# Token lists from one-hot products and row gathers in the experts, in a text and image layer with a mixture of experts

## The edit

`plan` and `combine` go as stages of their own. `dispatch` stores each group's normalized rows to DRAM in the order of the tokens. For each token and choice it forms one-hot rows: VectorE one for the column of the list (tile half of an expert) and GpSimd two for the lane, one of them weighted with the token tile's number and one with the token's lane. TensorE multiplies them and sums over all groups in two PSUM banks, which at the end hold, for every slot, the number of its token. `dispatch` ends with the plan's arithmetic and turns the banks into two lists in SBUF, the source row and the result row of each slot. In `experts` GpSimd copies a tile's entries of the lists and gathers its 256 rows by two indirect transfers; SyncE loads weights only. The combination follows in the block of the experts.

The normalization's last step moves from VectorE to ScalarE, a sum from VectorE to GpSimd, and `dispatch` reads the attention's output in place instead of through copies.

```diff
+                for g in range(GROUPS):
+                    b = g % 2
+                    sp.wait_ge(z_done, 4 * g + 4)
+                    rows = z_d[512 * g:512 * g + 512, :].rearrange("(t p) c -> p t c", p=P)
+                    sp.dma_start(rows[:, :, 0:C], z[b][:, :, :]).then_inc(z_sent[b], 16)
+                    sp.dma_start(rows[:, :, C:2 * P], z[b][:, :, P:C]).then_inc(z_sent[b], 16)
+                    if g + 2 < GROUPS:
+                        keep_rows(g + 2)
+                sp.wait_ge(z_sent[0], 32 * (GROUPS // 2 + 1))
+                sp.wait_ge(z_sent[1], 32 * (GROUPS // 2))
...
+                def total(g):
+                    b = g % 2
+                    pool.wait_ge(hk_in[b], 16 * (g // 2 + 1))
+                    pool.wait_ge(xp_done, 4 * g + 4)
+                    pool.tensor_tensor(h[:, 4 * g:4 * g + 4, :], hk[b][:, :, :], xp[b][:, :, :], ALU.add).then_inc(sum_done, 1)
+
+                def lane_hots(g):
+                    b = g % 2
+                    pool.wait_ge(q_done, g + 1)
+                    pool.wait_ge(prep, 4)
+                    if g > 1:
+                        pool.wait_ge(list_done, g - 1)
+                    for i in range(8):
+                        at = q[b][:, i // 2, i % 2:i % 2 + 1]
+                        pool.tensor_scalar(tile_lane[b][:, i, :], lanes[:, :], at, entry[:, 4 * g + i // 2, i % 2:i % 2 + 1],
+                                           ALU.is_equal, ALU.mult).then_inc(lane_done, 1)
+                        pool.tensor_scalar(row_lane[b][:, i, :], lanes[:, :], at, lane,
+                                           ALU.is_equal, ALU.mult).then_inc(lane_done, 1)
+
+                for g in range(GROUPS):
+                    total(g)
+                    if g > 0:
+                        lane_hots(g - 1)
+                lane_hots(LAST)
...
+                def column_hots(g, part):
+
+                    b = g % 2
+                    dve.wait_ge(place, 4 * g + 4)
+                    if g > 1:
+                        dve.wait_ge(list_done, g - 1)
+                    for i in part:
+                        dve.tensor_scalar(by_expert(hot_col[b][:, i, :])[:, :, 0:width(g)], by_expert(columns[:, :])[:, :, 0:width(g)],
+                                          cf[:, i // 2, i % 2:i % 2 + 1], None, ALU.is_equal).then_inc(col_done, 1)
...
+                def split_slots(g):
+
+                    dve.wait_ge(prod_done, 2 * g + 2)
+                    dve.tensor_reduce(sl[:, :, :], prod[:, :, :, :], AX_X, ALU.add).then_inc(sl_done, 1)
+                    dve.wait_ge(sl_done, g + 1)
+                    if g == LAST:
+                        dve.tensor_tensor(si[:, :, :], sl[:, :, :], pad, ALU.add).then_inc(place, 1)
+                    else:
+                        dve.tensor_copy(si[:, :, :], sl[:, :, :]).then_inc(place, 1)
+                    dve.wait_ge(place, 4 * g + 2)
+                    dve.tensor_scalar(ci[:, :, :], si[:, :, :], 7, None, ALU.arith_shift_right).then_inc(place, 1)
+                    dve.wait_ge(place, 4 * g + 3)
+                    if g > 0:
+                        dve.wait_ge(col_done, 8 * g)
+                    dve.tensor_copy(cf[:, :, :], ci[:, :, :]).then_inc(place, 1)
+                    dve.wait_ge(place, 4 * g + 4)
+                    if g > 1:
+                        dve.wait_ge(lane_done, 16 * (g - 1))
+                    dve.scalar_tensor_tensor(out=q[g % 2][:, :, :], in0=cf[:, :, :], scalar=-float(P), in1=sl[:, :, :],
+                                             op0=ALU.mult, op1=ALU.add).then_inc(q_done, 1)
...
+                for g in range(1, GROUPS):
+                    add(g)
+                    if g > 1:
+                        earlier(g - 1)
+                    statistics(g)
+                    if g > 1:
+                        column_hots(g - 2, range(4))
+                    moments(g)
+                    if g > 1:
+                        column_hots(g - 2, range(4, 6))
+                    variance(g)
+                    if g > 1:
+                        column_hots(g - 2, range(6, 8))
+                    inverse(g)
+                    logit(g - 1)
+                    center(g)
+                    choose(g - 1)
+                    slots(g - 1)
+                    split_slots(g - 1)
+
+                earlier(LAST)
+                logit(LAST)
+                column_hots(LAST - 1, range(8))
+                choose(LAST)
+                dve.tensor_tensor(diff[:, :], v8[:, :, 1], v8[:, :, 0], ALU.subtract).then_inc(diff_done, 1)
+                slots(LAST)
+                split_slots(LAST)
+                earlier(GROUPS)
+                column_hots(LAST, range(8))
...
+                dve.wait_ge(list_done, GROUPS)
+                hole = say(dve.scalar_tensor_tensor(out=empty[:, :], in0=tile_list[:, 0:LIST], scalar=0.5,
+                                                    in1=wide[:, P + LIST:P + 2 * LIST], op0=ALU.is_lt, op1=ALU.mult))
...
+                def enlist(g):
+
+                    b = g % 2
+                    for i in range(8):
+                        pe.wait_ge(col_done, 8 * g + i + 1)
+                        pe.wait_ge(lane_done, 16 * g + 2 * i + 2)
+                        hot = by_expert(hot_col[b][:, i, :])[:, :, 0:width(g)]
+                        final = g == LAST and i == 7
+                        pe.matmul(by_expert(tile_list[:, 0:LIST])[:, :, 0:width(g)], tile_lane[b][:, i, :], hot, start=False, stop=final)
+                        mm = pe.matmul(by_expert(row_list[:, 0:LIST])[:, :, 0:width(g)], row_lane[b][:, i, :], hot, start=False, stop=final)
+                    mm.then_inc(list_done, 1)
...
+                for g in range(GROUPS):
+                    if g + 1 < GROUPS:
+                        project(g + 1)
+                    if g > 1:
+                        enlist(g - 2)
+                    transposes(g)
+                    if g > 0:
+                        count(g - 1)
+                    logits(g)
+                enlist(LAST - 1)
+                count(LAST)
+                pe.wait_ge(seen_done, GROUPS)
+                pe.wait_ge(place, 4 * LAST + 1)
+                pe.matmul(lg_rk[:, 128:128 + EXPERTS], ones[:, :], seen[:, :], start=True, stop=True).then_inc(rank_done, 1)
+                enlist(LAST)
...
                 def load(t):
                     k = t % 3
                     e = sp.value_load(table[0:1, 0, t:t + 1], min_val=0, max_val=EXPERTS - 1)
-                    row = sp.value_load(table[0:1, 1, t:t + 1], min_val=0, max_val=SURPLUS + SLOTS)
-                    if t > 2:
-                        sp.wait_ge(t_done, t - 2)
-                        sp.wait_ge(place_done, t - 2)
-                    rows = queue_d[bass.ds(row, SLOTS), :].rearrange("(t p) c -> p t c", p=P)
-                    sp.dma_start(xr[k][:, :, 0:QUEUED], rows).then_inc(x_in[k], 16)
-                    sp.dma_start(xr[k][:, :, QUEUED:], rows[:, :, 1 + P:QUEUED]).then_inc(x_in[k], 16)
...
+                all_stored(sp)
+                for g in range(GROUPS):
+                    for rows, tiles in spans(g):
+                        sp.dma_start(tiles(first), rows(y_d)).then_inc(got_in[g], 16)
+                        sp.dma_start(tiles(second), rows(y_d, ROWS)).then_inc(got_in[g], 16)
+                for g in range(GROUPS):
+                    sp.wait_ge(row_done, min(4 * g + 4, FULL + 1))
+                    for rows, tiles in spans(g):
+                        sp.dma_start(rows(out_d), tiles(second)).then_inc(sent, 16)
+                sp.wait_ge(sent, 16 * (GROUPS + 1))
...
             def _(pool):
-                for t in range(MOE_TILES):
-                    k = t % 2
-                    pool.wait_ge(x_in[t % 3], 32 * (t // 3 + 1))
+                def gather(t):
+                    b = t % 3
+                    at = pool.value_load(table[0:1, 1, t:t + 1], min_val=0, max_val=LIST_ALL - SUB)
                     if t > 2:
+                        pool.wait_ge(t_done, t - 2)
+                        pool.wait_ge(x_in[b], 32 * (t // 3))
                         pool.wait_ge(stored[(t - 3) % 2], 16 * SUB * ((t - 3) // 2 + 1))
-                    pool.tensor_copy(place[t % 3][:, :], xr[t % 3][:, :, 0]).then_inc(place_done, 1)
+                    pool.tensor_copy(source[b][:, :], list_from[:, bass.ds(at, SUB)]).then_inc(source_done, 1)
+                    pool.tensor_copy(place[b][:, :], list_to[:, bass.ds(at, SUB)]).then_inc(place_done, 1)
+                    pool.wait_ge(source_done, t + 1)
+                    for j in range(SUB):
+                        pool.indirect_dma_start(xr[b][:, j, :], None, z_d,
+                                                bass.IndirectOffsetOnAxis(source[b][:, j:j + 1], 0)).then_inc(x_in[b], 16)
+
+                def scatter(t):
                     pool.wait_ge(place_done, t + 1)
                     for j in range(SUB):
                         pool.wait_ge(y_done, SUB * t + j + 1)
```

(183 more changed lines are left out.)

610 lines of the change are left out of this document (243 added, 367 removed).

## The computation

```python
h = tok(x)                                   # 64 images: 36 patches and a class token each, width 192
h = concatenate([h, txt(x_txt)], axis=1)     # 32 text tokens each: 64 * 69 = 4416 tokens
h = h + attn(_layernorm(h))                  # 12 heads of 16
h = h + ffn(_layernorm(h))

def ffn(x):                                  # x: 4416 tokens of 192
    x = x + attention(layernorm(x, ln1)) @ proj_w.T + proj_b
    t = layernorm(x, ln2)
    logits = t @ gate_w.T + gate_b           # 8 experts
    top_val, top_idx = top_k(logits, 2)
    score = softmax(top_val)
    cw = zeros((T, 8)).at[arange(T)[:, None], top_idx].add(score)
    out = zeros_like(t)
    for e in range(8):
        he = gelu(t @ w1[e].T + b1[e])       # hidden width 768
        out = out + cw[:, e:e+1] * (he @ w2[e].T + b2[e])
    return x + out
```

## Baseline

| | |
|---|---|
| time, median of 3 runs | 1325.79 us (1319.27 to 1326.78) |
| profiled execution: time, span | 1318.35 us, 1316.7 us |
| mean granted TensorE clock | 0.881 |
| busy: TensorE, VectorE, ScalarE, GpSimd | 81%, 60%, 49%, 34% |
| TensorE in slices 27, 28, 29 of 40 (about 856 to 955 us) | 3, 0, 6 tenths |
| `experts` and `combine`, DMA moved (900 to 1280, 1280 to 1317 us) | 221, 275 GB/s |
| indirect scatters of `dispatch` | 72, 998 ns each on GpSimd |
| indirect scatters of `experts` | 84, 962 ns each on GpSimd |

### Profiler output for the unedited kernel

How to read it: one execution, slowest core, us unless ns; L and a number is a source line. 1 busy time by engine, 2 the same in 40 slices (tenths; PEclk the granted TensorE clock), 3 DMA queues, 4 the chain that set the end, 5 groups by cost and what they waited for, 6 DMA issues and landing times. The chain is left out here.

```text
span 1316.7 us, 30498 instructions
## 1 busy us (share of the span) xinstructions
PE 1064.4 (81%) x10432; PEld 951.6 (72%) x10432; DVE 785.6 (60%) x2523; ACT 648.9 (49%) x1338; POOL 445.1 (34%) x581
## 2 busy tenths in 40 slices
PE   5746899999997669999999678830699999999960
PEld 5735787887776557788887567720699999999960
DVE  5456487678775865777777556632444444444427
ACT  0131476577764726777776412210555566656520
POOL 5714666566630042222222036660022222222220
PEclk8967999799997879999999866555799999999985
DMA  9932666666551274666555144324678888888819
GB/s 257 172 79 75 165 159 158 141 147 144 142 111 45 73 171 113 150 137 148 135 135 133 27 126 138 114 80 101 205 243 241 239 243 251 241 247 238 241 64 309
DMA packets 144145, 208.62 MB, mean 158 GB/s; under 512 B 39610, under 2 KB 107322, under 8 KB 143868
## 3 DMA queue, kind: packets, MB, share of 16 engines
q1 hardware_dynamic: 131356, 186.63, 54.9%
q0 software_dynamic: 9024, 18.53, 5.2%
q10 hardware_dynamic: 3616, 1.55, 0.5%
HBM read 144.22 MB, written 55.34 MB: 152 GB/s over the span
## 5 line engine op out<-in xcount | busy, mean ns | idle before, releaser
L708 DVE TENSOR_REDUCE qkv_w_mt_ps<-qkv_w_s_ps 69x6 f32<-69x414 f32 x256 | 150.7, 590 | 126.5 <-PE qkv_w_s_ps L820 126.5
L1683 PE MATMUL moe_down<-moe_w,moe_ht 128*128 128x192 f32 x1008 | 170.6, 327 | 0.0
L1570 POOL DMA_INDIRECT y_scratch<-moe_y,moe_place x84 | 80.8, 962 | 265.3 <-DVE moe_y L1637 247.9
L608 ACT ACTIVATE qkv_w_qs<-qkv_w_mt_ps,qkv_w_parity 24x414 fp32r<-24x414 f32 x256 | 139.9, 593 | 55.4 <-PE qkv_w_mt_ps L844 49.3
L820 PE MATMUL qkv_w_s_ps<-qkv_w_ks,qkv_w_qs 96*69 96x140 f32 x1536 | 159.1, 241 | 5.5 <-DMA qkv_w_ks<-parts_scratch 4.9
L1683 PEld LDWEIGHTS moe_down<-moe_w,moe_ht 128*128 128x128 f32 x1008 | 162.9, 191 | 0.0
L1602 ACT ACTIVATE moe_ht<-moe_up,moe_b 128x256 f32<-128x256 f32 x252 | 105.1, 472 | 110.8 <-PE moe_up L1674 108.5
L820 PEld LDWEIGHTS qkv_w_s_ps<-qkv_w_ks,qkv_w_qs 96*69 96x69 f32 x1536 | 122.0, 142 | 33.4 <-DMA qkv_w_ks<-parts_scratch 4.9
L625 ACT ACTIVATE qkv_w_pt<-qkv_w_st_ps 69x414 f32<-69x414 f32 x256 | 128.0, 512 | 13.0 <-PE qkv_w_st_ps L853 9.9
L1617 DVE TENSOR_TENSOR moe_lo<-moe_raw,moe_hi 128x768 fp32r<-128x768 f32 x42 | 40.2, 958 | 154.3 <-ACT moe_hi L1584 154.3
L853 PE MATMUL qkv_w_st_ps<-qkv_w_qs,qkv_w_ks 128*69 128x140 f32 x768 | 102.0, 242 | 24.2 <-ACT qkv_w_qs L608 23.9
(11 more groups left out here) (235 smaller groups left out, 2602.2 us busy)
## 6 DMA issues: line engine op xcount, KB each, us to landing
moe_w<-w2T_dram SPq DMA_DIRECT2D x42, 576.0 KB, 4.0
qkv_w_qs<-parts_scratch SPq DMA_DIRECT2D x192, 105.0 KB, 4.6
qkv_w_ks<-parts_scratch SPq DMA_DIRECT2D x96, 210.0 KB, 5.3
moe_raw<-w1T_dram SPq DMA_DIRECT2D x42, 384.0 KB
moe_raw<-w1T_dram SPq DMA_DIRECT2D x84, 192.0 KB
parts_scratch<-qkv_w_high SPq DMA_DIRECT2D x32, 420.0 KB, 2.5
parts_scratch<-qkv_w_low SPq DMA_DIRECT2D x32, 420.0 KB, 3.0
moe_xr<-queue_scratch SPq DMA_DIRECT2D x42, 193.0 KB, 2.6
```

Of the source, the lines that this page charges most:

```text
L608: act.activation(qs[c % 3][PARTS:PARTS + 2 * HEADS, x, :, PITCH * b:PITCH * b + SEQ], mt_ps[PARTS:PARTS + 2 * HEADS, 0:SEQ].unsqueeze(1).t ...
L708: dve.tensor_reduce(nm[b2][:, 6 * half:6 * half + 6], s_ps[half][0:SEQ, 0:6 * PITCH].rearrange("p (h t) -> p h t", t=PITCH)[:, :, 0:SEQ], ...
L1570: pool.indirect_dma_start(y_d, bass.IndirectOffsetOnAxis(place[t % 3][:, j:j + 1], 0), y[k][:, j, :], None).then_inc(stored[k], 16)
L1683: mm = pe.matmul(down[j % 2][:, 0:C], ht[k][:, s, P * j:P * j + P], w2[t % 3][:, s, :], start=(s == 0), stop=(s == 5))
```

## Forecast, written ahead of the run

The prediction took the experts as bound by TensorE before, and by a ring through GpSimd's gathers and scatters after the change. It summed 1326 - 45 + 187 + 20 = 1488 us, range 1415 to 1575.

## Measured

The kernel now needs 30.4% more time.

The changed kernel takes 1725.4 us (median, 1721.9 to 1729.3) against 1323.0 us: 1.304 times the time, 95% interval 1.299 to 1.310. The prediction was 1488 us, range 1415 to 1575. The side was right, the size far too small.

What follows compares the result with a forecast made beforehand.

Steps and rivals of the forecast that it cites:

- the ring: Experts: gather t+2 waits for scatter t-1 to land, TensorE needs its rows after tile t+1's first product; 12.6 us against 7.8.
- +207 there: Experts: 187 us for the longer tiles (4.8 us on 39 tiles) and 20 us for TensorE's lower clock.
- The step that named the ring: Experts: gathers issued behind scatters that must land first close a ring through one tile; slower had chance 0.89.
- The step that sized it: Experts: summed the steps of one tile to 12.6 us against 7.8, or 187 us over 39 tiles.
- gather's landing: Experts: the two gathers of a tile land in 1.4 us.
- transposes, second product, bias, waking GpSimd: Experts: transposes and second product 4.5 us a tile, adding the bias and waking GpSimd together 1.1.
- scatter's landing: Experts: the second scatter lands in 1.4 us, as read in the gate stage.
- TensorE's clock: Experts: TensorE works about 8 us of each 12.6, its clock falls at times; half a microsecond per tile, 20 us.
- The 45 us that were to be saved: Outside the experts: 40 us saved around the plan stage and 5 us from joining the combination.
- the gate's groups: Gate stage: the groups keep about their length, with no time added.
- the plan's removed barrier, fills and reload: Plan stage: barrier, filler stores and queue reload go, where TensorE idles from about 877 to about 930; 40 us saved.
- the joined combination: Combination joined to the experts' block: 5 us saved.

## Afterwards

### Why the prediction was wrong: the ring was seen, its steps were sized in a quieter stage

**The main cause.** In the changed kernel GpSimd issues the gather of a tile's rows behind the scatter of three tiles earlier and waits until that scatter has landed. TensorE needs the gathered rows before it can run the second product whose result the next scatter carries. So a tile takes as long as this ring: 18.2 us against 8.0 (the prediction took 7.82 from one pair of scatters; they lie 7.0 to 9.1 us apart). The experts went from 345.5 to 746.1 us, +400.6 of the profiled +410.8; the prediction had +207 there and -45 elsewhere. With two more place buffers, the gather issued ahead of the scatter and its wait moved two tiles back, the experts took 345.4 us and the kernel 1324.6 us, 1.0005 times the kernel before (0.9968 to 1.0042). That shows the cause; the gathers themselves cost the experts nothing once they run ahead. Whether fewer of these three edits would do wasn't tried, but for one more buffer without the new order: 1687.4 us.

**The step that named the ring held.** The prediction followed the same ring, step for step, and gave slower a chance of 0.89.

**The step that sized it failed.** It summed the ring to 12.6 us, and 0.5 more for the clock; measured, as means of 29 tiles (landing is counted from the end of the last issue to the instruction that waits for it):

| step | predicted | measured |
|---|---|---|
| list copies and two gather issues | 3.2 | 3.1 |
| gather's landing | 1.4 | 2.0 |
| transposes, second product, bias, waking GpSimd | 5.6 | 7.3 |
| second scatter's issue | 1.0 | 1.0 |
| scatter's landing | 1.4 | 4.8 |
| sum | 12.6 | 18.2 |

The largest miss is the scatter's landing, 3.4 us of 5.6. The 1.4 was read in the gate stage of the kernel before, where DMA moved 65 GB/s (860 to 877 us) against 221 in the experts. In the experts, 1.3 MB of weights are loaded in the same microseconds. The DMA view of the kernel before had it already: the experts' scatters took longer from issue to landing than those of the gate (medians, last column).

```profile
y_scratch<-moe_y,moe_place POOLq DMA_INDIRECT x84, 4.1
queue_scratch<-disp_z,disp_slot_i POOLq DMA_INDIRECT x72, 2.5
```

With the weight loads of 39 tiles cut from 1.3 to 0.16 MB (these tiles then compute with what is left in the buffers), the landing fell to 2.8 us. By the packets (the pieces of a transfer) in the traces, the second scatter's first packet then started 0.7 us after its issue instead of 2.2, and its last ended after 2.2 us instead of 4.1 (means). With that cut and the landing wait gone, a tile took 12.8 us. That this is near the predicted 12.6 is chance: the sum has 1.4 us of a landing that this kernel doesn't wait for, and its other steps took 12.8 us instead of 11.2. Either edit alone brought little, 17.2 us without the wait and 16.9 us with light weights. Without the wait, the gather went out into the weight traffic and landed after 5.6 us instead of 2.0; with the weights cut as well, it landed in 2.0 again. Whether it was held up by the weights alone or also by the scatter ahead of it, which they had delayed, and why 2.8 us of landing are left where the gate stage showed 1.4, stays open.

The Trainium skill says, in "DMA: Bandwidth & Descriptors", section "Issuing engines are not separate DMA queues", that transfers started by the scalar, sync and GpSimd engines all run on the same 16 DMA engines and interleave. The runs agree: without the landing wait, GpSimd's gather landed after 2.0 us with SyncE's weight loads cut and after 5.6 us with the whole of them.

**TensorE's clock was sized too small.** The prediction allowed 0.5 us a tile. From the transposes to the second scatter it was 1.7 us more than summed (7.3 against 5.6): TensorE waits some 8 us for the rows in each tile, the granted clock of the experts was 0.78 as a mean of full and half speed (0.71 in this stretch alone), and transposes that took 0.27 us before took 0.42. With the landing wait gone and the weight loads cut, eight of 31 tiles had the full clock through the stretch, and it took 5.3 us. With the ring cut the clock was 1.00 and the transposes took 0.27 us again. A slower clock lengthens the product that the ring goes through; that each microsecond of waiting lowers the clock in turn isn't shown: with the weight loads cut alone TensorE waited only 6.2 us a tile, and the stretch had a clock of 0.66 and took 7.8 us.

**The 45 us that were to be saved did not come.** The prediction said that the gate's groups (512 tokens each) keep their length, that the plan's removed barrier, fills and reload save 40 us, and the joined combination 5 more. The end did get shorter, by 8.3 us. But the experts' first transposes came 18.5 us later instead of 40 earlier. Each of the 16 lane products of a group takes 0.81 us on GpSimd, so GpSimd needed 12.9 us of products and 1.8 us of sum for a group that had lasted 12.7 us; the groups stretched to 16.6 us. The prediction named the products, but gave them no duration. With the same products on VectorE (0.31 us each) groups took 13.0 us, the first transposes came at 913.1 us instead of 944.7, and the kernel took 1690.2 us. So the transposes began 13 us earlier than in the kernel before, still not 40. The additions with which VectorE begins each token tile of the gate (first and last start in us) show the rest; the kernel before, the changed one, and the one with the products on VectorE:

```profile
L1209 DVE TENSOR_TENSOR disp_xp<-disp_acc,all_h x36: 345/347/358, 752.3 to 854.9; 128x192 f32<-128x192 f32 x36
```

```profile
L1251 DVE TENSOR_TENSOR disp_xp<-disp_acc,all_h x36: 345/347/358, 756.2 to 882.7; 128x192 f32<-128x192 f32 x36
```

```profile
L1235 DVE TENSOR_TENSOR disp_xp<-disp_acc,all_h x36: 347/349/359, 758.7 to 861.8; 128x192 f32<-128x192 f32 x36
```

From the first to the last of them it took 102.6, 126.5 and 103.1 us. From the last to the experts' first transposes it took 71.3, 62.0 and 51.3 us, so of the 40 us that the removed work was to bring, 9 came, and 20 with the products on VectorE. The estimate of 40 came from an idle stretch of TensorE, not from a sum of what goes and what replaces it.

### What to carry to other kernels

When a queue that runs in order carries both the result of one tile and the input of a later one, write the ring down: who waits for whose landing, and how many tiles lie between. Two more buffers and the other order of two issues together were worth 400 us here. Take the landing of a transfer from the stage in which it will run, with that stage's traffic, and don't expect the steps of a ring to come off one by one: a wait that is removed can reappear in the next transfer. Work moved to an engine that is "free" gets a duration per unit of the loop before it is called free.

### What the runs showed of the hardware that was not expected

- The indirect transfers here lost much more than the bulk loads beside them: a gather of 256 rows landed 2.0 us after its issue with little other traffic and 5.6 us with 1.3 MB of weights issued around it. Against the changed kernel, where the gather ran behind the weight loads, the 576 KB load kept its median of 4.1 us from issue to landing, and the 384 and 192 KB loads rose by 0.4 (5.3 to 5.7 and 6.2 to 6.6 us).
- A comparison and product on 128x128 bf16 with two scalars per partition took 0.81 us on GpSimd and 0.31 us on VectorE, 2.6 times. The Trainium skill, "GPSIMD Engine Reference", section "Engine selection", calls one-input elementwise operations on GpSimd roughly line rate; for this small operation the trace differs.
- The mean granted clock of the experts went with the length of a tile: 0.78 at 18.2 us, 0.80 at 17.2 and at 16.9 us, 0.90 at 12.8 us, and 1.00 with the ring cut (8.1 us).
